# Bias rows in the second slot, feed-forward ahead of the transposes, and two products on tiles of 64 columns, in the first chunk of a transformer kernel

## The diff under test

The condition product and the constants are each computed on two tiles of 64 columns in place of one of 128. The bias rows move from the first to the second slot, on TensorE behind the projection, on VectorE ahead of the first addition of the bias, which now waits for them. In the slots of the first chunk `ff_up` stands ahead of the transposes; only the third and fourth slot have one.

```diff
 condition():
                     for k in range(KT):
-                        x = mm(psum[:, 3, jk * B:(jk + 1) * B], wg[:, k, jk * P:(jk + 1) * P], condT[:, k, :],
-                               start=k == 0, stop=k == 1)
+                        for h in range(2):
+                            x = mm(psum[64 * h:64 * h + 64, 3, jk * B:(jk + 1) * B],
+                                   wg[:, k, jk * P + 64 * h:jk * P + 64 * h + 64], condT[:, k, :],
+                                   start=k == 0, stop=k == 1)
...
 gate_constants():
-                            x = mm(psum[:, 3, 2 * i + m:2 * i + m + 1], w[:, k, m * P:(m + 1) * P], col(b, k),
-                                   start=k == 0, stop=k == 1)
+                            for h in range(2):
+                                x = mm(psum[64 * h:64 * h + 64, 3, 2 * i + m:2 * i + m + 1],
+                                       w[:, k, m * P + 64 * h:m * P + 64 * h + 64], col(b, k), start=k == 0, stop=k == 1)
...
 slot(c, p) of TensorE:
                     gate_constants()
                     fold_values(0)
                     value_tile(0, 0)
-                    bias_rows()
                 if summed:
                     ff_down(*summed)
...
                 if closed:
                     out_proj(*closed)
+                if first_slot(c, p, 1):
+                    bias_rows()
+                filling = isinstance(c, int) and c == 0
+                if filling and fed:
+                    ff_up(*fed)
                 if opens(c):
                     transposes(c, p)
...
                     pv(c, p)
-                if fed:
+                if fed and not filling:
                     ff_up(*fed)
...
 add_bias(q, i) of VectorE:
                 dve.wait_ge(f_done, u)
+                dve.wait_ge(row_done, 2)
...
 slot(c, p) of VectorE:
-                if first_slot(c, p, 0):
+                if first_slot(c, p, 1):
                     bias_rows()
                 if projected:
                     add_bias(*projected)
```

## The computation

```python
q = z @ Wq + bq;  k = z @ Wk_is + bk_is;  v = z @ Wv_is + bv_is       # 16 heads
is_ctx = softmax(q k^T * scale + causal) v @ Wo_is + bo_is
g_tokens = (g @ Wg + bg).reshape(B, 4, D)                             # g: the condition
k_cs, v_cs = g_tokens @ Wk_cs + bk_cs, g_tokens @ Wv_cs + bv_cs
cs_ctx = softmax(q k_cs^T * scale) v_cs @ Wo_cs + bo_cs
gate = sigmoid(concat(is_ctx, cs_ctx) @ Wgate + bgate)
fused = gate * cs_ctx + (1 - gate) * is_ctx
x = ln(z + fused);  x = ln(x + gelu(x @ W1 + b1) @ W2 + b2);  out = x @ Wout + bout
```

## Where the time went without the edit

| | before |
|---|---|
| time, median of 3 runs | 988.25 us (983.39 to 988.36) |
| profiled execution, its time | 986.43 us |
| profiled execution, its span | 984.3 us |
| mean granted TensorE clock | 0.987 of full speed |
| TensorE busy | 944.4 us (96%) |
| VectorE busy | 552.9 us (56%) |
| ScalarE busy | 494.5 us (50%) |
| GpSimd busy | 214.4 us (22%) |

### Profiler output for the unedited kernel

How to read it: one execution, slowest core, us unless ns; L and a number is a source line. 1 busy time by engine, 2 the same in 40 slices (tenths; PEclk the granted TensorE clock), 3 DMA queues, 4 the chain that set the end, 5 groups by cost and what they waited for, 6 DMA issues and landing times.

```text
span 984.3 us, 39447 instructions
## 1 busy us (share of the span) xinstructions
PE 944.4 (96%) x16212; PEld 809.5 (82%) x16212; DVE 552.9 (56%) x1330; ACT 494.5 (50%) x1302; POOL 214.4 (22%) x361
## 2 busy tenths in 40 slices
PE   9879999999999999999999888999999999999897
PEld 5647877878788878778778777999999999999655
DVE  2665766866766766776757653333333343343655
ACT  1225565565655655656556553444444444444663
POOL 2022222221322222232221312111121111111230
PEclk9879999999999999999999999999999999999998
DMA  9621122221321222122221031121121100000005
GB/s 300 177 66 23 65 67 44 72 65 37 103 46 46 82 43 85 43 43 85 61 46 44 1 102 49 32 49 41 39 47 36 35 13 15 15 13 14 13 1 171
DMA packets 73302, 57.27 MB, mean 58 GB/s; under 512 B 42656, under 2 KB 57888, under 8 KB 73248
## 3 DMA queue, kind: packets, MB, share of 16 engines
q1 hardware_dynamic: 73248, 56.52, 21.7%
HBM read 35.39 MB, written 12.71 MB: 49 GB/s over the span
## 4 chain that ended last, share of the span: by engine, by line
PE 82%; DVE 6%; ACT 3%; issue 3%; POOL 0%; ACTq 0%; DVEq 0%; POOLq 0%
PE psum L469 30%; PE psum L1279 12%; PE psum L1288 10%; PE psum L1139 3%; PE psum L1184 3%; PE psum L1146 2%; PE psum L1158 2%; PE psum L1198 2%; PE psum L1297 2%; PE psum L1240 2%; PE psum L1243 2%; PE psum L1216 2%; PE psum L1249 1%; PE psum L1244 1%; PE psum L1241 1%
## 5 line engine op out<-in xcount | busy, mean ns | idle before, releaser
L469 PE MATMUL psum<-arena 128*64 128x64 f32 x10240 | 299.8, 222 | 1.7 <-issue 1.7
L469 PEld LDWEIGHTS psum<-arena 128*64 128x64 f32 x10240 | 299.3, 138 | 2.3 <-issue 2.1
L1279 PE MATMUL psum<-arena 128*128 128x128 f32 x1024 | 122.5, 278 | 2.4 <-ACT arena L1623 1.8
L1279 PEld LDWEIGHTS psum<-arena 128*128 128x128 f32 x1024 | 116.7, 192 | 5.6 <-issue 3.4
L1288 PE MATMUL psum<-arena 128*128 128x256 f32 x512 | 118.9, 385 | 0.6 <-ACT arena L1653 0.6
L1288 PEld LDWEIGHTS psum<-arena 128*128 128x128 f32 x512 | 94.6, 190 | 13.6 <-ACT arena L1653 0.8
L1442 DVE TENSOR_REDUCE arena<-psum 128x16 f32<-128x1024 f32 x32 | 39.2, 1224 | 116.0 <-PE psum L1190 116.0
L786 ACT ACTIVATE arena<-psum 128x256 f32<-128x256 f32 x64 | 24.7, 385 | 138.3 <-PE psum L469 138.3
L641 DVE TENSOR_TENSOR arena<-arena 128x128 f32<-128x128 f32 x64 | 18.8, 294 | 130.3 <-ACT arena L786 130.3
L1724 POOL TENSOR_TENSOR arena<-arena 128x256 f32<-128x256 f32 x32 | 23.3, 728 | 287.5 <-DVE arena L1478 287.5
L1653 ACT ACTIVATE arena<-psum,arena 128x128 f32<-128x128 f32 x256 | 71.9, 372 | 26.7 <-PE psum L1279 26.6
(11 more groups left out here) (160 smaller groups left out, 1592.8 us busy)
## 6 DMA issues: line engine op xcount, KB each, us to landing
arena<-in_xT SPq DMA_DIRECT2D x16, 512.0 KB, 4.2
vw_dram<-arena SPq DMA_DIRECT2D x32, 256.0 KB, 4.0
arena<-vw_dram SPq DMA_DIRECT2D x64, 128.0 KB, 2.7
arena<-arena SPq DMA_DIRECT2D x64, 64.0 KB, 2.4
arena<-in_x_nat SPq DMA_DIRECT2D x8, 512.0 KB, 4.1
arena<-arena SPq DMA_DIRECT2D x128, 32.0 KB, 2.9
arena<-taps_dram SPq DMA_DIRECT2D x16, 256.0 KB, 3.6
out<-arena SPq DMA_DIRECT2D x16, 256.0 KB, 2.4
```

The costliest lines, as they stand in the source:

```text
L469: x = mm(psum[COLS * c:COLS * c + COLS, bank, at:at + B], w[:, COLS * c:COLS * c + COLS], src[:, k, :], start=False, stop=stop, skip_group ...
L1279: x = mm(psum[:, 6 + half, j * P:(j + 1) * P], w1[:, k, f * P:(f + 1) * P], x1T[:, k, :], start=k == 0, stop=k == 1)
```

## On the chip

The kernel needs nearly the same time, 0.35% less.

| | before | after |
|---|---|---|
| time, median (10 runs each) | 985.83 us | 982.75 us |
| ratio of the times, 95% interval | | 0.9965 (0.9952 to 0.9978) |
| profiled execution, its time | 986.43 us | 983.59 us |
| profiled execution, its span | 984.3 us | 981.8 us |
| mean granted TensorE clock of it | 0.987 | 0.990 |

A forecast was written before the change was run, and what follows sets the result against it. TensorE was taken to bound the kernel, busy for 96% of the span. The terms 1.6 + 2.6 + 1.7 + 4.9 - 4 gave 6.8 us less, so about 981.5 us, range 975 to 988 us.

The forecast's parts named there:

- The tiles: Condition product and constants on tiles of 64 columns: 1.3 us less, with 0.3 us for the constants, 1.6 us in the sum.
- The bias rows: Moved from first to second slot, into TensorE's idle 3.69 us: 2.6 us, plus 1.7 us from avoiding the low clock.
- filled pause: Second slot, ahead of the transposes: the bias rows fit into the idle 3.69 us, worth about 2.6 us.
- The feed-forward in the third slot: Starts once ScalarE has written its input, ahead of the transposes: 1.9 us gained, about 3 us from the clock.
- The fourth slot: Gives back 4 us: feed-forward waits for VectorE's sum, and no longer covers the wait for the next queries.
- two waits: Fourth slot: feed-forward for VectorE's sum of the tile before, and after the transposes for the next queries; 4 us for both.
- the way to a slower kernel: Fourth slot's waits drop the clock to 0.50 into the second chunk, late loads delay the start: about 993 us.
- After the first chunk: TensorE hardly pauses once the first chunk is over, so what the first chunk gains should reach the end.

## Review

### Why the prediction came out in range but twice too large

The changed kernel was forecast at 981.5 us, 6.8 us less than the 988.25 us then known, and took 982.75 us, 3.1 us less than the 985.83 us beside it (ratio 0.9965, 0.9952 to 0.9978). That the time itself came within 1.3 us of the forecast is in part luck: the median of three runs that the forecast started from lay 2.4 us above the later one of ten. A gain of over 0.5% had been given a chance of 0.62; the measured 0.35% fell into the class within 0.5%, which had been given 0.29.

**The main cause.** The two products on tiles of 64 columns (the condition product and the constants) win by themselves as much as the whole change: with them alone the kernel took 982.69 us against 986.58 (ratio 0.9960). The new order of the work (the bias rows and the feed-forward moved, the products on 128 columns) won 2.5 us by itself (983.56 against 986.02, ratio 0.9978), but on top of the tiles nothing that these times can tell: both bring the projection of the second slot forward, and it cannot start before the folded values are back from DRAM. The first four loads landed at 40.70 us in the changed kernel and the projection started at 40.90, after 3.09 us of idleness; with the tiles alone they landed at 40.80 and it started at 41.00. In all five profiles in which the projection waits, it starts 0.20 us after this landing. The change then placed the bias rows behind this wait in place of into it, and that is most of what is missing from the forecast: with the bias rows ahead of the projection the kernel took 979.67 us against 986.58 (ratio 0.9932), 6.7 us less by the ratio. How the feed-forward and the moved rows share in the order's effect on top of the tiles was not measured, as no run had the tiles with only one of them.

**The tiles: forecast 1.6 us, measured 3.9 us (2.4 to 5.5 by the interval).** The condition product became 1.6 us shorter, 3.68 to 2.08 us, where 1.3 us had been counted; a record of 64 columns passes in 33 ns (2.08 us over 64) against 115 ns. The Trainium skill, TensorEngine Tiling (Array Packing), section Tiling Modes, says that different tiles can load weights and multiply in parallel; this trace agrees as far as it goes: a record of half the columns takes 33 ns, less than half of 115. The constants went from 1.95 to 1.08 us, though the wait for VectorE behind them grew from 1.53 to 2.07 us, so 0.3 us came through, as forecast. What was left out is the clock of the first slot. From 30 to 35 us it stood at 0.50 before, where the first value product took 3.78 us; in the profiles with both products on tiles it was 1.00, 1.00 and 0.80, in the four with neither 0.50 to 0.52, and with the tiles alone the value product took 1.99 us. With the condition product alone on tiles the clock was 0.83 there, fell to 0.53 from 45 to 50 us, and the kernel won 0.8 us (ratio 0.9990, no certain change). Which of the two products brings the clock, or how much of it was chance, stays open.

**The bias rows: forecast 4.3 us (2.6 us of filled pause and 1.7 us of clock), on top of the tiles not to be seen; this is the step that failed.** The forecast took the 3.69 us pause ahead of the second slot's transposes as free space that stays where it is when the slot starts sooner. It does not. The scores moved forward by 6.15 us, the loads from DRAM by about 1.1 us (issued at 36.14 us in place of 37.24). The pause moved ahead of the projection, and the bias rows, placed behind it, stood between it and the transposes, whose softmax was ready at 44.24 us. The transposes came at 47.88 us; with the tiles alone and the bias rows left in the first slot they came at 46.03 us. VectorE's two operations on the rows (0.69 and 0.41 us) then go ahead of its copy of the transposed scores, and the scores of the third slot started 2.92 us later than with the tiles alone (53.22 against 50.30); part of that gap is that the run with the tiles alone had the full clock in this slot. The clock fell too, to 0.66 between 40 and 45 us, behind the new wait. With the bias rows ahead of the projection and all else as in the change, the wait shrank to 0.46 us, the transposes started at 43.87 us and the kernel took 979.67 us (ratio 0.9932, 0.9918 to 0.9946), 3.2 us less by the ratios than the whole change. The moved bias rows were not a loss in themselves: alone, without the tiles, they won 1.6 us by the ratio (0.9984, 0.9970 to 0.9998).

**The feed-forward in the third slot: forecast 4.9 us, measured 4.8 us.** The forecast let the feed-forward start in the pause of the softmax and keep the clock up, and so it went. From its scores to those of the fourth slot TensorE took 20.65 us before and 15.86 after. In four profiles with the feed-forward ahead of the transposes this stretch took 15.71 to 15.86 us, in four without 19.52 to 20.65. The feed-forward started after 1.28 us of idleness, where the transposes had stood behind 3.25 before, and the clock from 65 to 70 us, 0.50 before, was 1.00.

**The fourth slot: forecast 4 us given back, measured 2.2 us.** The forecast had two waits here, and one came: the feed-forward waited 1.73 us for VectorE's sum of the tile before. The other, for the queries of the next chunk, does not show: TensorE has no idle time ahead of the next scores at 89.73 us. Nor did the clock fall behind this wait, which the forecast had named as the way to a slower kernel; it was 1.00 from 75 to 85 us. So the term was sized too large: the slot took 20.65 us against 19.33, and the one behind it 17.11 against 16.19, so 1.32 and 0.92 us longer. The net gain of the feed-forward in the profile is therefore 2.6 us (4.79 less 2.24). In the time of the kernel with the feed-forward alone moved little was seen: 986.30 us against 986.58 (ratio 0.9993, 0.9979 to 1.0007). Its profile has the fall of the clock that the next paragraph tells of.

**After the first chunk.** The forecast let the gain reach the end whole. In the profile 5.19 us of lead reached the end of the first block, and 1.65 us went as the recurrences began, at a clock of 0.83 from 600 to 620 us that was 1.00 before. That fall of the clock was in five of the eight profiles (the whole change, the bias rows alone, the feed-forward alone, the order without the tiles, the condition product alone on tiles) and not in the kernel before, the tiles alone and the bias rows ahead of the projection. It goes with no single part of the change; whether it is chance was not settled. Another 1.0 us of the lead went between the start of the recurrences and the end of the span, from a cause that is not known.

### What to carry to other kernels

A pause that a profile shows ahead of an operation lasts as long as what comes before it stays put. Before filling it, ask what will end last when the stage starts sooner: here data from DRAM landed only 2 us before the old schedule wanted them, and filler ahead of that wait was worth 3 us more than the same filler behind it. Gains of two parts of a change that run into the same wait do not add: here the tiles alone brought 0.4%, the new order alone 0.2%, and both together 0.35%.

### What the runs showed of the hardware that was not expected

The granted clock differs between runs of one and the same kernel, and the time with it. Over 46 runs of the kernel before, the mean clock lay between 0.982 and 0.993; runs at 0.992 and above took 983.33 to 985.45 us, runs at 0.985 and below 985.55 to 989.38 us. The Trainium skill, TensorE: Matmul & The Clock Gate, Part 1, says that how many matmuls run at the low clock varies from run to run of one kernel; these runs agree, by their mean clocks. A single profile thus shows where the clock fell in one run, and two microseconds of difference between two profiles can be that alone.

A matmul of one column took as long as one of 64 columns where each needs 128 columns of weights of its own: 122 ns (1.95 us over 16 records) against 115 ns. Halving the columns of weights and alternating two tiles brought both to 33 and 34 ns.
